# Rounding constants of four quantizations and one normalization move from VectorE to ScalarE

### What does this kernel compute?

```python
def fp4_quant_dequant(x):
    xb = x.reshape(shape[:-1] + (shape[-1] // BLOCK, BLOCK))
    scale = jnp.maximum(jnp.max(jnp.abs(xb), axis=-1, keepdims=True) / 6.0, 1e-12)
    xn = xb / scale
    idx = jnp.searchsorted(_MID, jnp.abs(xn))
    return (_GRID[idx] * jnp.sign(xn) * scale).reshape(shape)

def fp4_linear(x, w):
    return jnp.einsum('bsk,nk->bsn', fp4_quant_dequant(x), fp4_quant_dequant(w))

# L1_ffn, with H = 128 and I = 352
gate, y = fp4_linear(x, w_gate), fp4_linear(x, w_up)
return fp4_linear(jax.nn.silu(gate) * y, w_down)

x = x + L1_ffn(_layernorm(x))          # the last of four such residual steps
```

### What does the change do?

The constant is made from the ratio's magnitude: ScalarE writes |ratio| x 2^22 as bf16, and VectorE takes the larger of it and HALVES inside the two rounding passes. This is done in four of the seven quantizations (weights, both halves of the rows, first pair of hidden values); the other three keep the masking and the max pass. ScalarE also normalizes the tiles of the last feed-forward, with bias -mean x rstd made on VectorE for four tiles at once; the means stay in the statistics tile. Two gated products stand ahead of the second quantization of rows. The scaling of the last hidden pair is issued tile by tile, and TensorE waits for each tile.

```diff
@@ -32,6 +32,7 @@
 FF = 352
 MASKED = 3.0e38
 HALVES = 1.5 * 2 ** 22
+MAGNITUDE = 2.0 ** 22
 VN = 96
 V0 = DH0 + 1
 W0 = H * V0 + VN - V0
...
@@ -337,12 +342,12 @@
                 sp.dma_start(out[t, :, :], x_rows[:, t, :]).then_inc(stored, 16)
             sp.wait_ge(stored, 16 * B)
-        def levels_scaled(engine, dst, n, scales):
+        def levels_scaled(engine, dst, n, scales, at=0):
             as_blocks = lambda v: v.rearrange("p (b c) -> p b c", c=GROUP)
             return engine.tensor_tensor(
-                as_blocks(dst), as_blocks(q_tmp[2][:, 0:n]),
-                scales[:, 0:n // GROUP].unsqueeze(2).broadcast_to([P, n // GROUP, GROUP]), ALU.mult)
+                as_blocks(dst[:, at:at + n]), as_blocks(q_tmp[2][:, at:at + n]),
+                scales[:, at // GROUP:(at + n) // GROUP].unsqueeze(2).broadcast_to([P, n // GROUP, GROUP]), ALU.mult)
         @block.gpsimd
         def _(pool):
@@ -597,7 +602,14 @@
             with act.Fori(0, B // 2 - 1) as i:
                 attend0(2 * i + 1, 1, True, True)
                 attend0(2 * i + 2, 0, True, True)
+            def magnitudes(k, n):
+
+                act.wait_ge(ratio_ready, k)
+                nc.scalar.activation(q_tmp[1].bitcast(BF16)[:, 0:n], q_tmp[0][:, 0:n], ACT.Abs,
+                                     scale=MAGNITUDE).then_inc(magnitude_ready, 1)
+
             attend0(B - 1, 1, True, False)
+            magnitudes(1, NWG)
             outT0(B - 1)
             save_y(B - 1)
@@ -713,6 +725,14 @@
                 act.wait_ge(xqT_ps, g + 1)
                 nc.scalar.activation(xqT[g], R[g][:, :], ACT.Copy).then_inc(xqT_rdy, 1)
+            def x4_normalized(g):
+
+                act.wait_ge(x4_shift, g + 1)
+                for t in range(4 * g, 4 * g + 4):
+                    last = nc.scalar.activation(rows_n[:, t, :], x_rows[:, t, :], ACT.Identity, bias=shifts[:, t:t + 1],
+                                                scale=rstd[:, B + t:B + t + 1])
+                last.then_inc(x4_normed, 1)
+
             def silus(t):
                 act.wait_ge(gu_ps, t + 1)
                 nc.scalar.activation(sil[t % 2], banks[2 + 2 * (t % 2)][:, 0:FF], ACT.Silu).then_inc(silu, 1)
@@ -720,6 +740,8 @@
             outT1(B - 2, O[1])
             transposed_z(B - 3, 1, O[1])
             save_o(B - 1)
+            x4_normalized(0)
+            magnitudes(2, 512)
             outT1(B - 1, R[1])
             transposed_z(B - 2, 0, R[1])
             rows_quantized(0)
@@ -730,7 +752,10 @@
                                  scale=vcol[:, R_G1:R_G1 + 1]).then_inc(zT_ready, 1)
             silus(2)
             silus(3)
+            magnitudes(3, 2 * FF)
+            x4_normalized(1)
             hidden_transposed(0)
+            magnitudes(4, 512)
             rows_quantized(1)
             silus(4)
             silus(5)
@@ -918,7 +943,7 @@
             def along(v, tiles=B):
                 return v.unsqueeze(1).broadcast_to([P, tiles, P])
-            def quantize_levels(src, n, scales, between=None):
+            def quantize_levels(src, n, scales, between=None, magnitudes=0):
@@ -931,22 +956,29 @@
                 spread = lambda v: v[:, 0:blocks].unsqueeze(2).broadcast_to([P, blocks, GROUP])
                 link(nc.vector.tensor_reduce(am[:, 0:blocks], as_blocks(src), axis=AX.X, op=ALU.max,
                                              apply_absolute_value=True))
-                link(nc.vector.tensor_scalar(scales[:, 0:blocks], am[:, 0:blocks], 1.0 / 6.0, 1e-12, ALU.mult, ALU.max))
+                link(nc.vector.tensor_scalar(scales[:, 0:blocks], am[:, 0:blocks], -1.0 / 6.0, -1e-12, ALU.mult, ALU.min))
                 link(nc.vector.reciprocal(rs4[:, 0:blocks], scales[:, 0:blocks]))
-                link(nc.vector.scalar_tensor_tensor(out=as_blocks(ratio), in0=as_blocks(src),
-                                                    scalar=1.0 - 2.0 ** -22, in1=spread(rs4), op0=ALU.mult,
-                                                    op1=ALU.mult))
-                link(nc.vector.tensor_scalar(step.bitcast(u32), ratio.bitcast(u32), 0x7F800000, None,
-                                             ALU.bitwise_and))
-                link(nc.vector.tensor_scalar(step, step, 1.0, HALVES, ALU.max, ALU.mult))
+                last = nc.vector.scalar_tensor_tensor(out=as_blocks(ratio), in0=as_blocks(src),
+                                                      scalar=-1.0 + 2.0 ** -22, in1=spread(rs4), op0=ALU.mult,
+                                                      op1=ALU.mult)
+                if magnitudes:
+                    last.then_inc(ratio_ready, 1)
+                else:
+                    link(last)
+                    link(nc.vector.tensor_scalar(step.bitcast(u32), ratio.bitcast(u32), 0x7F800000, None,
+                                                 ALU.bitwise_and))
+                    link(nc.vector.tensor_scalar(step, step, 1.0, HALVES, ALU.max, ALU.mult))
                 if between:
                     between()
-                return rounded(n)
-
-            def rounded(n):
-                ratio, step, sum_ = (t[:, 0:n] for t in q_tmp)
-                link(nc.vector.tensor_tensor(sum_, ratio, step, ALU.add))
-                return nc.vector.tensor_tensor(sum_, sum_, step, ALU.subtract)
+                if not magnitudes:
+                    link(nc.vector.tensor_tensor(sum_, ratio, step, ALU.add))
+                    return nc.vector.tensor_tensor(sum_, step, sum_, ALU.subtract)
+                step = q_tmp[1].bitcast(BF16)[:, 0:n]
+                dve.wait_ge(magnitude_ready, magnitudes)
+                dve.wait_ge(ratio_ready, magnitudes)
+                link(nc.vector.scalar_tensor_tensor(out=sum_, in0=step, scalar=HALVES, in1=ratio, op0=ALU.max, op1=ALU.add))
+                return nc.vector.scalar_tensor_tensor(out=sum_, in0=step, scalar=HALVES, in1=sum_, op0=ALU.max,
+                                                      op1=ALU.subtract)
@@ -1063,7 +1095,7 @@
                 divide(A, t, 0, DH0)
                 divide(A, t, 1, DH0)
-            quantize_levels(w4, NWG, sc4[0], last_outputs).then_inc(w4_levels, 1)
+            quantize_levels(w4, NWG, sc4[0], last_outputs, 1).then_inc(w4_levels, 1)
             rows_after(t - 1, 1 - par)
             x_rows_normed(t - 1, 1 - par)
             rows_before(t, par)
@@ -1178,12 +1210,11 @@
                 nc.vector.bn_stats(stat[:, 2 + par, :], x_rows[:, t, :]).then_inc(x4_moments, 1)
             def x4_mean(t, par):
-                nc.vector.bn_aggr(mv[:, 2 + par, :], stat[:, 2 + par, :]).then_inc(x4_moments, 1)
+                nc.vector.bn_aggr(mv[:, B + t, :], stat[:, 2 + par, :]).then_inc(x4_moments, 1)
             def x4_variance(t, par):
                 dve.wait_ge(x4_moments, count(t, 3, 5))
-                nc.vector.tensor_copy(means[:, bass.ds(t, 1)], mv[:, 2 + par, 0:1])
-                nc.vector.tensor_scalar(vpe[:, bass.ds(t + B, 1)], mv[:, 2 + par, 1:2], EPS, None, ALU.add)\
+                nc.vector.tensor_scalar(vpe[:, bass.ds(t + B, 1)], mv[:, B + t, 1:2], EPS, None, ALU.add)\
                     .then_inc(x4_moments, 1)
             def divide1(t, rows):
@@ -1253,19 +1284,19 @@
             dve.wait_ge(x2_ready, 2)
             for t in range(1, B):
                 attend1_vecs(t)
-            def x4_normalized(g):
-
-                for t in range(4 * g, 4 * g + 4):
-                    dve.wait_ge(x4_powed, count(t))
-                    last = nc.vector.tensor_scalar(rows_n[:, t, :], x_rows[:, t, :], means[:, t:t + 1],
-                                                   rstd[:, B + t:B + t + 1], ALU.subtract, ALU.mult)
-                link(last)
+            def x4_shifts(g):
+
+                at = slice(B + 4 * g, B + 4 * g + 4)
+                dve.wait_ge(x4_powed, count(4 * g + 3))
+                nc.vector.scalar_tensor_tensor(out=shifts[:, 4 * g:4 * g + 4], in0=mv[:, at, 0], scalar=-1.0,
+                                               in1=rstd[:, at], op0=ALU.mult, op1=ALU.mult).then_inc(x4_shift, 1)
             def quantize_rows(g, between=None):
                 at = slice(g * 512, (g + 1) * 512)
+                dve.wait_ge(x4_normed, g + 1)
                 if g:
                     between = lambda: dve.wait_ge(hq_rdy, 1)
-                last = quantize_levels(rows_n.rearrange("p b d -> p (b d)")[:, at], 512, sc4[g], between)
+                last = quantize_levels(rows_n.rearrange("p b d -> p (b d)")[:, at], 512, sc4[g], between, 2 + 2 * g)
                 if g:
                     last.then_inc(levels_ready, 1)
                 else:
@@ -1285,14 +1316,15 @@
                 if g:
                     levels_read = (xq_rdy, 2) if g == 1 else (hq_rdy, g)
                     between = lambda: dve.wait_ge(*levels_read)
-                last = quantize_levels(hidden[g % 2], 2 * FF, sc4[0 if g != 2 else 1], between)
```

(22 more changed lines are left out.)

### What did one profiled run look like?

The page is one execution under the profiler, slowest core; times in us unless marked ns, Lnnn a source line. Parts: engine busy times, 40 slices in busy tenths (PEclk is TensorE's granted clock), DMA queues, the critical chain, the costliest instruction groups (busy, mean ns, idle before and its releaser), DMA issues.

```text
span 322.5 us, 5653 instructions
## 1 busy us (share of the span) xinstructions
PE 258.3 (80%) x1914; PEld 174.8 (54%) x1914; DVE 242.4 (75%) x613; ACT 128.3 (40%) x231; POOL 107.8 (33%) x84
## 2 busy tenths in 40 slices
PE   0469979987899999999779999765988863927945
PEld 0334434566788788888655555423655532515534
DVE  0677999755468778669979666897679878699792
ACT  0147868550514542453122244554456431411211
POOL 4214999994304315011242211252102221131110
PEclk9999999997899999999999999995799995885885
DMA  7900000000000000200000000000000000000001
GB/s 206 323 16 1 0 0 0 2 0 2 0 2 1 2 2 0 69 2 0 4 0 0 0 2 2 0 0 2 0 2 2 3 2 0 0 0 2 17 16 33
DMA packets 9682, 5.76 MB, mean 18 GB/s; under 512 B 2198, under 2 KB 9146, under 8 KB 9658
## 3 DMA queue, kind: packets, MB, share of 16 engines
q1 hardware_dynamic: 8576, 4.30, 5.1%
q10 hardware_dynamic: 1081, 1.14, 1.0%
HBM read 4.92 MB, written 0.52 MB: 17 GB/s over the span
## 4 chain that ended last, share of the span: by engine, by line
PE 58%; DVE 28%; issue 7%; ACT 3%; DMA 1%; POOL 1%; ACTq 1%; DVEq 0%
PE outs L1494 9%; DVE negmax L1134 4%; PE ring L1435 3%; PE scores L1477 3%; PE scores L1804 3%; PE scores L1393 3%; PE scores L1401 2%; PE outs L1414 2%; PE scores L1410 2%; PE scores L1395 2%; PE ring L1455 2%; PE scores L1610 2%; PE outs L1508 2%; DVE big L936 2%; DVE big L948 2%
## 5 line engine op out<-in xcount | busy, mean ns | idle before, releaser
L367 POOL TENSOR_TENSOR rn<-ssq,mhalf 128x24 f32 (+1 forms) x8 | 33.2, 4168 | 12.3 <-DVE ssq L841 12.2
L1494 PE MATMUL outs<-big,pe_room 128*128 128x96 f32 x256 | 35.5, 294 | 0.6 <-ACT pe_room L561 0.6
L1494 PEld LDWEIGHTS outs<-big,pe_room 128*128 128x128 f32 x256 | 32.8, 205 | 4.1 <-issue 2.1
L877 DVE TENSOR_REDUCE negmax<-ring 128x4 bf16<-128x1024 f32 x16 | 19.5, 1221 | 9.2 <-PE ring L1459 9.2
L371 POOL TENSOR_TENSOR qkn<-big,rn 128x1536 f32<-128x1536 f32 x8 | 22.1, 2762 | 9.3 <-PE ring L1435 9.1
L1134 DVE TENSOR_REDUCE negmax<-ring 128x4 bf16<-128x1024 f32 x16 | 19.5, 1220 | 3.7 <-PE ring L1688 3.6
L678 ACT ACTIVATE pe_room<-scores 128x1024 f32<-128x1024 f32 x16 | 15.5, 1021 | 16.1 <-PE scores L1711 16.1
L838 DVE COPY big<-scores 128x512 f32 (+1 forms) x24 | 16.4, 685 | 4.5 <-ACT pe_room L514 4.4
L428 POOL TENSOR_TENSOR rstd<-vpe,mhalf 128x4 f32<-128x4 f32 x8 | 8.1, 1010 | 28.7 <-DVE vpe L907 28.7
L1477 PEld LDWEIGHTS scores<-big 64*128 64x128 f32 x256 | 16.9, 189 | 0.4
L867 DVE CAST pe_room<-big 128x512 bf16<-128x512 f32 x16 | 10.0, 624 | 9.4 <-ACT big L549 7.4
(11 more groups left out here) (264 smaller groups left out, 651.9 us busy)
## 6 DMA issues: line engine op xcount, KB each, us to landing
c_rows<-in_ctx SPq DMA_DIRECT2D x1, 512.0 KB, 4.8
x_rows<-in_x SPq DMA_DIRECT2D x1, 512.0 KB, 6.1
qkn<-in_w SPq DMA_DIRECT2D x1, 512.0 KB, 8.1
wkv_s<-in_wkv SPq DMA_DIRECT2D x1, 512.0 KB, 9.1
out_rows<-x_rows SPq DMA_DIRECT2D x8, 64.0 KB, 1.5
cst<-in_consts ACTq DMA_DIRECT2D x1, 454.0 KB, 7.4
bc<-in_vecs ACTq DMA_DIRECT2D x1, 384.0 KB, 7.0
qkn<-in_qweights SPq DMA_DIRECT2D x1, 384.0 KB, 7.3
```

The source lines that it names most:

```text
L367: nc.gpsimd.tensor_tensor(rn[:, t, :], ssq[:, t, :], mhalf[:, :], ALU.pow).then_inc(normed, 1)
L877: nc.vector.tensor_reduce(negmax0[par][:, :].rearrange("p (e k) -> p e k", e=2)[:, :, 2 * g:2 * g + 2], ring[:, :].rearrange("p (e k n) -> ...
L1494: last = mm(O[h // 4][:, (h % 4) * VN:(h % 4 + 1) * VN], probs[half][:, e * PAIRS + pair, :], v0[:, t, half, h * V0:h * V0 + VN], start=(h ...
```

### How long did it take before?

| what | value |
|---|---|
| median of 3 runs (lowest, highest) | 323.97 us (323.44, 326.98) |
| the profiled execution: own time, span | 324.49 us, 322.5 us |
| busy of the span: PE, DVE, ACT, POOL | 258.3 (80%), 242.4 (75%), 128.3 (40%), 107.8 (33%) us |
| weight quantization on DVE, first to last pass | 150.30 to 160.05 us |
| DVE busy in 282 to 290 us, in 308 to 316 us | 7.62 of 8 us, 7.67 of 8 us |
| eight gate and up products (L1804): from 280.06 us, from 296.21 us | 2.53 us, 5.02 us |
| granted TensorE clock: 282 to 290, 290 to 294, 294 to 301, 301 to 308 us | 0.84, 0.50, 0.50, 0.99 |

### What happened to the run time?

New time over old: 0.9927, so faster.

| | before | after |
|---|---|---|
| median of 15 runs (lowest, highest) | 323.55 us (322.95, 327.57) | 322.06 us (320.31, 325.97) |
| ratio of the times, 95% interval | | 0.9927 [0.9898, 0.9956] |
| profiled execution: own time, span | 324.49 us, 322.5 us | 321.96 us, 320.1 us |
| busy DVE, ACT | 242.4, 128.3 us | 235.2, 134.4 us |

The change is faster by 0.7% (0.4 to 1.0). The ratio goes by the runs in the fast state, all but the one of 325.97 us, and is not that of the medians, which lie 1.5 us apart. VectorE lost 7.2 us of work; the span lost 2.4.

What follows compares the result with a forecast made beforehand. VectorE was taken to bound the kernel where the change acts. The terms -1.5 + 0.5 - 1.8 - 0.4 = -3.2 us gave near 320.7 us; it predicted 320.6 us, range 318.8 to 322.8.

Steps and rivals of the forecast that it cites:

- Weights: Weight quantization: masking and max pass, 0.74 us each, leave VectorE, with ScalarE's one pass hidden behind other VectorE work; -1.5 us.
- First half of the rows: Normalizations moved to ScalarE stand behind the last attention output's copy; two dropped passes give back 0.9 us; net +0.5 us.
- Hidden pair and second half: Two passes of 0.53 us go, the second normalization's 2.17 us becomes about 1.8, two further dropped passes win little; together -1.8 us.
- The third: Second half of the rows: little is won from two dropped passes, since ScalarE first evacuates the transposed hidden block.
- Last scaling: Scaling of the last hidden pair takes 0.89 us; TensorE could start after half of it; -0.4 us.
- the way to slower: Moved gaps let TensorE's granted clock fall; two more slow sets of eight gate products would end at 325.7 us; chance 0.07.

### Why was the prediction right in its range, and wrong in one term and one reason?

The prediction was 320.6 us, 318.8 to 322.8, with 0.50 for faster by over 1% and 0.43 for within 1%. Measured were 322.06 us, ratio 0.9927 [0.9898, 0.9956]: inside the range, and within 1%, which it held the second likeliest. Its terms came to -3.2 us, which from 323.97 is 320.8 and not the 320.7 it wrote; nothing hangs on that.

**Main cause.** The gain is made between the first hidden pair and the second half of the rows. There the changed kernel takes 11.71 us instead of 13.34, and the kernel before with this part alone reaches 321.82 us, ratio 0.9904 [0.9866, 0.9941], as much as the whole change. Of the 1.63 us, the hidden pair's two passes are worth 1.1 (12.25 us with that part alone) and the rows 0.6 (12.74 with theirs alone). In the profiled executions a further 1.2 us comes behind it, since the eight gate products run in 4.31 us instead of 5.02 (granted clock 0.61 and 0.52 over them) and the transposes ahead of them in 0.66 instead of 1.11.

**Weights: forecast -1.5, measured -0.3. This step failed.** The prediction said that ScalarE's pass hides behind about 2 us of other VectorE work, and counted both passes of 0.74 us as won. ScalarE's pass did hide (1.13 us, done at 155.72). But that other work holds a division of TensorE's mixing products, which in the kernel before ended only 0.35 us ahead of the division. With the passes gone VectorE arrives early and waits 1.10 us for them. With the two passes put back into the changed kernel the weight quantization takes 9.76 us, without them 9.46. The chain of waits before ran through VectorE without a gap and showed nothing of this second path, 0.35 us shorter.

**First half of the rows: forecast +0.5, measured +0.7.** The mechanism was right: on ScalarE the normalization stands behind the copy of the last attention output, which waits for TensorE. The four took a little longer than estimated (1.64 us against 1.5). On VectorE they had ended 1.41 us ahead of the quantization, and not just before it as the prediction read them; the path ran through VectorE in between, so this changes nothing. The Trainium skill, in "ScalarE: Activation LUTs", section "What ACT_TABLE_LOAD costs", gives 186 ns plus 0.833 ns per column, 93 ns more for each pointer operand, and an overlap of 93 ns between neighbours; an estimate from that page is 4 x 0.479 - 3 x 0.093 = 1.64 us, and the trace agrees with its 1.64. With the four activations ahead of that copy in the queue, the rounding starts 7.99 us after the copy of the next to last attention output, against 10.75 in the changed kernel and 10.05 before the change, and the kernel took 319.74 us, ratio 0.9802 [0.9727, 0.9877] (four runs).

**Hidden pair and second half: forecast -1.8, measured -1.6.** Right in size, and in two of its three reasons: two passes of 0.53 us leave, and the normalization's 2.17 us become 1.8 with the handover (286.44 to 288.23). The third was wrong. The constant of the second half wins little (0.2 us, for two passes of 0.43), but not because ScalarE first evacuates the transposed hidden pair: it was done with that at 290.07, before the ratio was there at 290.24, and waited 0.20 us for it. VectorE waits 0.75 us for the constant because it has nothing else to do between the ratio and the rounding, so that ScalarE's pass of 0.63 us shows in full. In the changed kernel with the weights' two passes put back, ScalarE was ready 0.69 us before the ratio, and VectorE waited the same 0.75. That this piece came out small, as forecast, is luck.

The same four normalizations cost VectorE 1.11 us in the first half and 2.17 in the second, where GpSimd scales the hidden pair at the same time; ScalarE takes 1.64 and 1.65 for them. In the second half three of the four take 0.33 to 0.34 us, as in the first, and one takes 1.40: it starts at 286.9, just behind GpSimd's scaling, and the next one starts at 288.2, when that ends.

```profile
286.78 1.42 POOL L343 TENSOR_TENSOR big<-big,sc 128x704 f32<-128x704 f32 x1 [0.60 <-DVE big L949]
```

The Trainium skill, "SBUF — State Buffer", section "SBUF: two separate sides", says that VectorE in a two-port mode and GpSimd share one pair of ports as an exclusive lock, while ScalarE never waits on anyone. The trace fits that, with one instruction held for about a microsecond; no run here moved GpSimd away to show it. Nor does the move need this to pay: in the first half, where none of the four was held, it wins from the better place in the queue (2.06 us, 10.05 to 7.99, with the two dropped passes).

**Last scaling: forecast -0.4, measured -0.36.** In one piece it takes 5.54 us from the last rounding pass to the last addition, tile by tile 5.18.

**What the sum left out.** The clock entered only as the way to slower; in the profiled execution it went the other way, by 1.2 us. That the total still lies near the forecast is in part luck: this gain, which the sum did not hold, made up for the 1.2 us that the weights fell short by. The four stages alone come to -0.3 + 0.7 - 1.6 - 0.4 = -1.6 us. With the gate products' 1.2, 0.1 at the first gate products, and 0.5 that the profiled execution lost before anything was changed, this is the 2.4 us between the spans. How much of the clock's part holds from run to run stays open: each kernel has one trace, and the lower and upper end of the ratio (1.4 and 3.3 us of 323.55) allow both.

### What carries over to other kernels?

Before counting a pass that leaves a busy engine, look at what its next instruction reads from another engine and when that was ready: a margin of a few tenths is all that can be won, however unbroken the chain looks. Work moved to an idle engine goes where its inputs are ready, not beside its old neighbours; here three places up in ScalarE's queue were worth 2.8 us. A pass handed to an idle engine is hidden only if the first engine has other work until the result comes; where it had none, the second half of the rows waited 0.75 us and won 0.2.

### What did the runs show of the hardware?

The granted clock of TensorE moved single stretches by a microsecond and more with the same code in them. In the kernel with the normalization of the first half moved ahead in ScalarE's queue two sets of products that nothing had changed took 3.67 us from start to end instead of 1.98 (TensorE, that kernel and then the changed one; the window of 206 to 211 us was granted 0.66 and 1.00), which is most of the 1.9 us by which its later stages began late:

```profile
207.34 1.97 PE L1634 MATMUL scores<-big,w1T 128*128 128x512 f32 x2 [0.25 <-ACT big L678]
209.10 1.91 PE L1635 MATMUL scores<-big,w1rot 128*128 128x512 f32 x2
```

```profile
207.16 1.12 PE L1634 MATMUL scores<-big,w1T 128*128 128x512 f32 x2 [0.25 <-ACT big L678]
208.12 1.02 PE L1635 MATMUL scores<-big,w1rot 128*128 128x512 f32 x2
```

This is why a change of a microsecond is better read from stretches of a trace than from one span.
